# Two Macaron blocks on one core: work at the stage boundaries moved into the last groups of the expert FFN, 23 slot tiles per half computed for 24, ranking moved to the end of attention

## The edit

- Slot tiles: the last group of each half computes 3 tiles for 4, so 23 per half; transposes, stores and buffers keep 24.
- Boundary FFN 1 to attention: normalisation of batch 0, its transposes, its four query/key projections and their splits run between the tiles of groups 9 to 11, in PSUM banks 0 and 1, as do the statistics of two quarters; the decay matrix of the linear attention (small operations on VectorE and ScalarE, a mask on GpSimd) goes from behind FFN 1 to groups 7 and 11 and batches 1 and 3 of attention.
- End of attention: the ranking of FFN 2's first half goes from batches 14 and 15 to the finish behind batch 15, all its scatters behind the last masks; ScalarE's row preparation goes from step 5 of the batch before to steps 0 and 1 of the same batch.
- Boundary FFN 2 to the dense experts: statistics, normalisation, router logits and routing of the first pass (and statistics and half the normalisation of the second) go from 27 units ahead of the loop to groups 8 to 11; residual adds of quarter 0 are put between the last gathers.

```diff
-                for k in range(HALF_T // 2, HALF_T):
+                g.wait_ge(S("f0_pos"), 3)
+                g.wait_ge(S("ea_lo"), PIECES)
+                for k in range(0, HALF_T):
                     f0_scatter(g, n, k)
-                ln_pool(g, s, PARTS - 1)
+                    if k == 5:
+                        p1_low_rows(g, n, HALF_C)
+                        p1_low_rows(g, n, HALF_C + 1)
+                        ln_pool(g, s, PARTS - 1)
...
-            for quarter in range(2):
-                for piece in range(PART_T // 2):
-                    f0_add(g, n, quarter, piece)
+                if k >= HALF_T - PART_T // 2:
+                    f0_add(g, n, 0, k - (HALF_T - PART_T // 2))
+            for piece in range(PART_T // 2):
+                f0_add(g, n, 1, piece)
             if s + 1 < len(stages):
                 ln_pool(g, s + 1, 0)
                 ln_pool(g, s + 1, 1)
+            else:
+                pre_rstd_pool(g, 0)
+                pre_rstd_pool(g, 1)
...
+        def tiles_of(g):
+
+            return CHUNK_T - (g % GROUPS_T == GROUPS_T - 1)
+
+        def tile_of(n, g, k=0):
+
+            a = 2 * n * GROUPS_T + g
+            return a * CHUNK_T + k - a // GROUPS_T
...
-                    if g < last:
+                    if g < last and k < tiles_of(g + 1):
                         if k == 0:
                             pe.wait_ge(S("f0_xT_lo"), G0 + g + 2)
 
-                        pe.wait_ge(S("f0_act"), (G0 + g) * CHUNK_T + k + 1)
+                        pe.wait_ge(S("f0_act"), tile_of(n, g, min(k + 1, tiles_of(g))))
                         up(1 - p, k, e_next[k])
                     if k == 0 and G0 + g > 1:
 
                         pe.wait_ge(S("f0_y"), G0 + g - 1)
                     if k == 1 and g + 2 <= last:
                         turn(g + 2)
-                    down(g, p, k, e[k])
+                    if k < tiles_of(g):
+                        down(g, p, k, e[k])
+                    side_pe(pe, n, g, k)
...
-        FIRST_UNIT = -U1 - 11
+        FIRST_UNIT = -3
...
-            return [(q, u - (q - 1) * U1) for q in (p, p + 1) if 0 <= q < len(PASSES)]
+            return [(q, u - (q - 1) * U1) for q in (p, p + 1) if 0 < q < len(PASSES)]
...
+        def misc(p, o):
+
+            return MISC if p else (0 if o < 10 else ACC)
...
+            for o in range(12, 16):
+                pre_pool(g, 0, o)
...
-                    if b == BATCH - 1 and h == 1:
-                        pe.wait_ge(S("at_v"), BATCH)
-                        f0_route_pe(pe, 2, 6, SEQ)
...
-                    if b == BATCH - 2:
-                        early_route_a(h)
-                    if b == BATCH - 1:
-                        early_route_b(h)
...
             def finish(b, p):
                 queries(b, p, 1)
-                p1_norm(v, s + 1, 1, HALF_C)
-                p1_norm(v, s + 1, 1, HALF_C + 1)
+                v.wait_ge(S("ea_lg"), PIECES)
+                link(v, v.scalar_tensor_tensor(sc0, lg_raw, INV_A, plain["br"][:, :].unsqueeze(1).broadcast_to([P, HALF_T, E0]),
+                                               ALU.mult, ALU.add))
                 divide(b - 1)
+                route_best(v)
+                route_one(v)
                 residual(b - 1)
                 bias_stats(b - 1)
+                p1_norm(v, s + 1, 1, HALF_C)
+                route_totals(v, 2, 6, SEQ)
+                route_before(v)
+                route_tiles(v)
+                route_pos(v, 2)
+                p1_norm(v, s + 1, 1, HALF_C + 1)
+                route_experts(v, 0)
                 for c in (HALF_C, HALF_C + 1):
                     p1_low(v, 1, c)
                 for c in (HALF_C, HALF_C + 1):
...
-                elif b == BATCH - 1:
-                    if h == 0:
-                        g.wait_ge(S("f0_pos"), 3)
-                        g.wait_ge(S("ea_lo"), PIECES)
-                    f0_scatter(g, 1, h)
-                    if h in (4, 6):
-                        p1_low_rows(g, 1, HALF_C + (h - 4) // 2)
...
+        def start_bank(j):
+
+            return 1 - j % 2
+
+        def start_turn(pe):
+            pe.wait_ge(S("at_xn"), 1)
+            for k in range(BATCH_T):
+                ins = pe.transpose(PS[:, 0, k * P:(k + 1) * P], xn[:, 0, k, :], ident[:, :])
+            ins.then_inc(S("at_xT"), 1)
+
+        def start_project(pe, j):
+            if j == 0:
+                split_ready(pe, "wqk", "bqk2")
+                loaded(pe, "ones16")
+                pe.wait_ge(S("at_xl"), 1)
+            elif j > 1:
+                pe.wait_ge(S("at_qk"), j - 1)
+            for i in range(2):
+                ps = PS[:, start_bank(j), i * SEQ:(i + 1) * SEQ]
+                w = slice((2 * QK_ORDER[j] + i) * P, (2 * QK_ORDER[j] + i + 1) * P)
+                pe.matmul(ps, hi["wqk"][:, w], xh, start=True, stop=False)
+                pe.matmul(ps, hi["wqk"][:, w], xl, start=False, stop=False)
+                pe.matmul(ps, lo["wqk"][:, w], xh, start=False, stop=False)
+                ins = pe.matmul(ps, rows2["bqk2"][:, w], const16["ones16"][:, :], start=False, stop=True)
+            ins.then_inc(S("at_qk_ps"), 1)
+
+        def start_high(act):
+            act.wait_ge(S("at_xT"), 1)
+            act.activation(xh, PS[:, 0, 0:SEQ], ACT.Copy).then_inc(S("at_xh"), 1)
+
+        def start_qk_high(act, j):
+            act.wait_ge(S("at_qk_ps"), j + 1)
+            act.activation(qk_hi[:, j, :], PS[:, start_bank(j), :], ACT.Copy).then_inc(S("at_qkh"), 1)
+
+        def start_norm(v, b):
+            normalise(v, xn[:, 0], b * BATCH_T, BATCH_T).then_inc(S("at_xn"), 1)
+
+        def start_low(v):
+            v.wait_ge(S("at_xh"), 1)
+            v.tensor_tensor(xl, PS[:, 0, 0:SEQ], xh, ALU.subtract).then_inc(S("at_xl"), 1)
+
+        def start_qk(v, j):
+            v.wait_ge(S("at_qkh"), j + 1)
+            q = QK_ORDER[j]
+            v.scalar_tensor_tensor(QKr[:, 0, 2 * q:2 * q + 2, :], qk_hi[:, j, :].rearrange("p (u q) -> p u q", u=2),
+                                   plain["neg_qlo" if q < 2 else "neg_klo"][:, :],
+                                   PS[:, start_bank(j), :].rearrange("p (u q) -> p u q", u=2), ALU.mult, ALU.add).then_inc(S("at_qk"), 1)
+
+        def side_pe(pe, n, g, k):
+            if n == 0:
+                if (g, k) == (10, 0):
+                    start_turn(pe)
+                elif (g, k) == (10, 3):
+                    start_project(pe, 0)
+                elif g == 11 and k < 3:
+                    start_project(pe, k + 1)
+            elif (g, k) == (10, 1):
+                pre_pe(pe, 0, -3)
+            elif (g, k) == (11, 0):
+                pre_pe(pe, 0, -1)
+            elif (g, k) == (11, 3):
+                pe.wait_ge(S("f0_y"), 4 * GROUPS_T - 1)
+                pre_pe(pe, 0, 10)
+
+        def side_act(act, n, g, k):
+            if n == 0:
+                if (g, k) == (10, 1):
+                    start_high(act)
+                elif g == 11:
+                    if k < 2:
+                        la_setup_act(act, k)
+                    start_qk_high(act, k)
+            elif (g, k) == (10, 0):
+                pre_act(act, 0, -4)
+                pre_act(act, 0, -3)
+            elif (g, k) == (10, 3):
+                pre_act(act, 0, -1)
+            elif (g, k) == (11, 1):
+                pre_act(act, 0, 3)
+            elif (g, k) == (11, 2):
+                pre_act(act, 1, -4)
+
+        def side_dve(v, n, g, k):
+            if n == 0:
+                if (g, k) == (7, 3):
+                    la_setup_dve(v, 0)
+                elif (g, k) == (8, 3):
+                    f0_stats_dve(v, 0, 0, 0)
+                elif (g, k) == (9, 3):
+                    ln_ready(v, 1, 0)
+                    start_norm(v, 0)
+                elif (g, k) == (10, 2):
+                    start_low(v)
+                elif g == 11:
+                    loaded(v, "neg_qlo", "neg_klo", "bo0")
+                    for j in range(4):
+                        if j < 2:
+                            la_setup_dve(v, j + 1)
+                        start_qk(v, j)
+                        if j == 1:
+                            start_norm(v, 1)
+                    f0_stats_dve(v, 0, 0, 1)
+            elif (g, k) == (8, 2):
+                pre_dve_b(v, 0, -11)
+            elif (g, k) == (8, 3):
+                pre_dve_b(v, 0, -10)
+                pre_dve_b(v, 0, -9)
+            elif (g, k) == (9, 0):
+                pre_dve_a(v, 0, -8)
+                pre_dve_b(v, 0, -8)
+                pre_dve_a(v, 0, -7)
+            elif (g, k) == (9, 1):
+                pre_dve_b(v, 1, -11)
+                pre_dve_b(v, 1, -10)
+            elif (g, k) == (9, 2):
+                pre_dve_b(v, 1, -9)
+                pre_dve_a(v, 1, -8)
+                pre_dve_b(v, 1, -8)
+            elif (g, k) == (9, 3):
+                pre_dve_a(v, 1, -7)
+                pre_dve_a(v, 0, -5)
+            elif (g, k) == (10, 0):
```

(58 more changed lines are left out.)

129 lines of the change are left out of this document (53 added, 76 removed).

## The computation

```python
def layernorm(x): m, v = mean(x), var(x); return (x - m) / sqrt(v + 1e-5)

def ffn0(x):                      # 8 experts, 128 -> 512 -> 128, each token to one expert
    expert = argmax(x @ wr + br)
    y = gelu(x @ w1[e] + b1[e]) @ w2[e] + b2[e]      # for e in range(8)
    return y[expert]              # by one_hot(expert)

def attn0(x):                     # 16 sequences of 256, 16 heads of 8, causal
    q, k, v = split(x @ W_qkv.T + b_qkv)
    return softmax(q @ k.T / sqrt(8) + causal) @ v @ W_o.T + b_o

def attn1(x):                     # linear attention with decay, state 128 x 128
    k = elu(x @ Wk + bk) + 1;  decay = sigmoid(decay_param)
    read_t = q_t @ mem;  mem = decay * mem + k_t v_t^T
    return read @ Wo + bo

def ffn1(x):                      # 32 routed + 8 zero experts, top 6
    scores = softmax(x @ classifier_weight.T)
    idx = top_k(scores + bias, 6);  w = scores[idx] * 2.5
    out = x * sum(w of zero experts)
    for e in range(32):
        gate, up = split(x @ Wgu[e].T);  out += w[e] * (silu(gate) * up @ Wd[e].T)
    return out

x = x + 0.5 * ffn0(layernorm(x))
x = x + attn0(layernorm(x))
x = x + 0.5 * ffn0(layernorm(x))
x = x + 0.5 * ffn1(layernorm(x))
x = x + attn1(layernorm(x))
x = x + 0.5 * ffn1(layernorm(x))
```

## Where the time went without the edit

| what | value |
|---|---|
| time, median of 3 (lowest to highest) | 1356.67 us (1356.15 to 1357.3) |
| profiled execution: its own time / its span | 1357.48 us / 1355.7 us |
| mean granted TensorE clock | 0.949 of full speed |
| PE busy | 1152.2 us, 85% |
| DVE busy | 1021.1 us, 75% |
| ACT busy | 710.8 us, 52% |
| POOL busy | 678.7 us, 50% |
| chain that ended last | PE 55%, DVE 24%, issue 9%, ACT 6%, POOL 5% |
| scatter to sorted_x, L530, POOL, x64 | mean 1112 ns |
| gather from sorted_y, L538, POOL, x64 | mean 989 ns |

### Its profile

The page is one execution under the profiler, slowest core; times in us unless marked ns, Lnnn a source line. Parts: engine busy times, 40 slices in busy tenths (PEclk is TensorE's granted clock), DMA queues, the critical chain, the costliest instruction groups (busy, mean ns, idle before and its releaser), DMA issues.

```text
span 1355.7 us, 27551 instructions
## 1 busy us (share of the span) xinstructions
PE 1152.2 (85%) x9496; PEld 685.6 (51%) x9496; DVE 1021.1 (75%) x2476; ACT 710.8 (52%) x1248; POOL 678.7 (50%) x825
## 2 busy tenths in 40 slices
PE   1169985888988888749995889999999999999998
PEld 1157763555655555437773335444554445545443
DVE  6755655787877878355555988888988988888885
ACT  3233442554666665323333556757667576666665
POOL 5750331653433333551151985656665566565664
PEclk9999995898999999559997999999999999999999
DMA  8232320000000000024121633423433334434354
GB/s 252 93 110 64 89 70 1 24 10 2 2 1 1 2 2 1 20 76 116 33 57 43 143 117 106 120 103 108 119 118 111 109 110 121 109 114 114 131 137 107
DMA packets 90753, 107.35 MB, mean 79 GB/s; under 512 B 13806, under 2 KB 54512, under 8 KB 89980
## 3 DMA queue, kind: packets, MB, share of 16 engines
q1 hardware_dynamic: 85944, 93.51, 23.7%
q0 software_dynamic: 4096, 8.40, 2.3%
q10 hardware_dynamic: 580, 3.68, 0.9%
HBM read 88.76 MB, written 16.78 MB: 78 GB/s over the span
## 4 chain that ended last, share of the span: by engine, by line
PE 55%; DVE 24%; issue 9%; ACT 6%; POOL 5%; SPq 0%; DMA 0%; POOLq 0%; DVEq 0%; ACTq 0%
PE PS L1129 5%; PE PS L1131 5%; PE PS L1130 5%; PE PS L639 3%; PE PS L627 3%; DVE R L1268 2%; PE PS L1152 2%; PE PS L1154 2%; PE PS L1153 2%; PE PS L623 2%; DVE R L1666 2%; PE PS L1459 2%; PE PS L629 2%; PE PS L641 2%; DVE PS L1256 2%
## 5 line engine op out<-in xcount | busy, mean ns | idle before, releaser
L1209 POOL TENSOR_TENSOR R<-R 128x512 f16<-128x512 f32 x256 | 297.0, 1161 | 209.1 <-ACT R L1194 208.6
L1194 ACT ACTIVATE R<-R 128x512 f16<-128x512 f32 x256 | 160.6, 627 | 152.5 <-DVE R L1268 151.6
L1256 DVE SCALAR_TENSOR_TENSOR PS<-PS,R 128x512 f32<-128x512 f32 x256 | 177.1, 692 | 69.9 <-PE PS L1131 47.7
L1268 DVE TENSOR_TENSOR R<-PS,R 128x512 f32<-128x512 f32 x256 | 174.3, 681 | 8.1 <-POOL R L1209 5.0
L1188 ACT ACTIVATE R<-PS 128x512 f32<-128x512 f32 x256 | 150.5, 588 | 54.8 <-PE PS L1131 53.2
L1570 ACT ACTIVATE R<-PS 128x768 f32<-128x768 f32 x128 | 103.4, 808 | 51.1 <-PE PS L1429 49.3
L694 ACT ACTIVATE R<-PS 128x512 f32<-128x512 f32 x96 | 57.3, 597 | 134.1 <-PE PS L629 120.6
L538 POOL DMA_INDIRECT R<-sorted_y,pos x64 | 63.3, 989 | 126.4 <-DMA sorted_y<-R 112.1
L1819 POOL TENSOR_TENSOR carrier<-minus_half 128x1 f32<-128x1 f32 x128 | 26.8, 209 | 192.2 <-ACT R L1570 191.7
L1129 PE MATMUL PS<-XH,wu_hi 128*128 128x512 f16 x256 | 97.7, 382 | 21.4 <-DVE R L1268 21.1
L735 DVE CAST R<-R 128x512 f16<-128x512 f32 x96 | 43.4, 452 | 95.5 <-PE PS L641 88.5
(11 more groups left out here) (308 smaller groups left out, 3191.7 us busy)
## 6 DMA issues: line engine op xcount, KB each, us to landing
R<-routed SPq DMA_DIRECT2D x512, 128.0 KB, 3.0
R<-sorted_x SPq DMA_DIRECT2D x12, 512.0 KB, 5.5
sorted_y<-R SPq DMA_DIRECT2D x24, 256.0 KB, 2.3
R<-in_w SPq DMA_DIRECT2D x2, 2048.0 KB, 8.2
sorted_x<-zeros SPq DMA_DIRECT2D x12, 256.0 KB, 4.8
X<-in_x SPq DMA_DIRECT2D x4, 512.0 KB, 5.0
out<-X SPq DMA_DIRECT2D x8, 256.0 KB, 3.1
sorted_x<-R,pos POOLq DMA_INDIRECT x64, 2.2
```

Of the source, the lines that this page charges most:

```text
L1194: act.activation(h_hi[:, (u - 1) % H_BUF, :], t2[:, (u - 1) % 2, :], ACT.Copy).then_inc(S("f1_hi"), 1)
L1209: g.tensor_tensor(h_lo[:, u % H_BUF, :], t2[:, u % 2, :], h_hi[:, u % H_BUF, :], ALU.subtract).then_inc(S("f1_lo"), 1)
L1256: v.scalar_tensor_tensor(PS[:, 2 + b, :], PS[:, 2 + b, :], INV_A, gate[:, u % G_BUF, :], ALU.mult, ALU.mult)\
L1268: v.tensor_tensor(t2[:, b, :], PS[:, 2 + b, :], w_rows[:, u % W_BUF, :], ALU.mult).then_inc(S("f1_t2"), 1)
```

## Timing with the edit

Faster: a run takes 2.6% less time than it did.

| | before | after |
|---|---|---|
| time, median of 3 (lowest to highest), us | 1356.67 (1356.15 to 1357.3) | 1321.96 (1318.4 to 1323.85) |
| profiled execution, its time / span, us | 1357.48 / 1355.7 | 1323.85 / 1322.1 |
| mean granted TensorE clock | 0.949 | 0.957 |

The ratio is 0.974 with a 95% interval of 0.9706 to 0.9773: 34.7 us less, where 1319 us had been forecast. The three runs after had clocks of 0.957, 0.959 and 0.962 in the order of falling time, 1323.85, 1321.96 and 1318.4 us.

What follows compares the result with a forecast made beforehand. Four places were taken as bound by chains, not by one engine's total: 19 + 9 + 5 + 10 = 43 us, less some 5 for stalls, gives 38 us less. Forecast 1319 us, range 1305 to 1334.

Steps and rivals of the forecast that it cites:

- First boundary: Expert FFN 1 to attention: chained steps move into groups 10 and 11; of 24 us about 19 go, about 5 stay.
- Stalls by the side work: Between FFN splits, where side work is put in order and TensorE waits for it: some 5 us lost.
- strongest way to a slower time: FFN groups: late gathers and adds stop VectorE and TensorE, clock halves, late scatters add 10 us: 1365 us; slower 0.02.
- Tiles: Inside the FFN: one tile less in four half passes, transposes kept, gives about 4 x 2.2 = 9 us.
- Second boundary: FFN 2 to dense experts: normalisation and logits move into groups 8 to 11, routing follows VectorE's last split: about 10 less.
- End of attention: Batches 14, 15 and finish: ranking leaves busy VectorE for its idle time, against later scatters; net 5 us less.
- the 8 us: End of attention: some 26 VectorE operations of about 0.33 us leave the busy part for the idle one, 8 us less.
- the 3 us forecast: Behind attention: scatters behind the last masks on GpSimd make the second FFN's first load come perhaps 3 us later.
- ten scatters of 1.11 us: GpSimd behind the last statistics: some ten of the half's 16 scatters, 1.11 us each, ahead of the second FFN's first load.

## Review

### Why the prediction was right, and where a step of it was wrong

The kernel went from 1356.67 to 1321.96 us, 34.7 less; 1319 was forecast, 38 less.

**Main cause.** Small dependent steps that stood alone between two stages were put between the matmuls of the last groups of the expert FFN. Of the 33.6 us between the spans of the profiled runs (1355.7 and 1322.1), 20.3 are the gap from the last FFN 1 matmul to attention's first score (23.4 to 3.1 us) and 8.4 the gap from the last FFN 2 matmul to GpSimd's first split in the dense experts (21.9 to 13.5). With the first boundary alone put back the kernel took 1339.2 us and the gap was 23.4 us again; with the second alone put back it took 1330.03 us and the gap was 22.0. The dense experts behind it took 610.3 us before and 610.4 after: nothing was given back.

**First boundary: 19 us forecast, 20.3 measured.** The forecast read the chain in which statistics, normalisation, four projections and their splits follow one another at half clock, and left about 5 us of side work on VectorE behind the last matmul. VectorE's first maximum did come 5.2 us behind the last down product (203.89 for 198.7), but TensorE's first score did not wait for it: 3.1 us stayed.

**Stalls by the side work: 5 us forecast, 3.7 measured, all in FFN 1.** Without the side work FFN 1's stretch was 115.5 us, with it 119.2. In FFN 2 it cost nothing that shows: 115.7 us with it and 116.8 without. The forecast's strongest way to a slower time, VectorE and TensorE stopped by waits and a clock that halves in the groups, did not come: TensorE's clock was 1.00 in every window of the changed kernel's groups from 96 to 200 us and from 590 to 698 us.

**Tiles: 9 us forecast, 9.6 measured** (4.7 in FFN 1, 120.2 to 115.5 without the side work, and 4.9 in FFN 2). The forecast took 2.2 us a tile; FFN 2, which computes two tiles less, was 4.9 us shorter. With all 24 tiles computed FFN 2 took 120.6 us again and the kernel 1328.14, 6.2 more.

**Second boundary: 10 us forecast, 8.4 measured.** The routing chain itself stayed nearly as long (from the first reduction to the first split 15.3 us for 16.5); it only began 1.8 us ahead of the last down product (696.39 for 698.2), where before it began 5.4 us behind it (728.86 for 723.5). Its end, 5.78 us from the scaled residual to the first split (5.69 before), was not touched. The chain calls it "issue", but the changed kernel's timeline shows the first tile's own work there: gate and up products on TensorE from 706.66 us on, the first of them 0.43 us apart at a granted clock of 0.50 and the later ones 0.21 at 1.00, then ScalarE and VectorE, and at 711.01 the ScalarE operation that the split at 711.71 waits for.

**End of attention: 5 us forecast, none measured. This is the step that failed.** The two stretches from attention's first score to FFN 2's first up product changed by -0.7 and +1.9 us. The forecast held that some 26 small VectorE operations (the ranking) would leave the busy batches 14 and 15 for a finish in which VectorE is idle, 8 us less, with 3 us paid for late scatters. The step that failed is the 8 us: it counted what leaves the batches and put at nothing what the same operations cost in the finish.
- The idle time was in the wrong place. In the kernel before, VectorE was 0.19 of 6 us busy only at the finish's end (562 to 568 us), and 5.06 of 6 at its beginning (544 to 550); the ranking had to go to the beginning, since the scatters need its result. There it stands in order ahead of a normalisation whose transposes TensorE waits for, in order ahead of the scores for the next exponentials: TensorE waits 2.16 and 4.09 us for it. With the ranking alone put back the two batches that it stands in took 40.8 us for 35.0, and the last batch's exponentials 17.1 us for 22.2. So it was moved from one chain into the next nearly at par: 5.8 us gained, 5.1 lost, 0.7 for the 8 forecast.
- The scatters cost less than the 3 us forecast, by a saving that it had not named. Ten of them, 1.26 us from start to start, now stand between the last statistics and FFN 2's first load, and from these statistics to FFN 2's first up product it takes 26.7 us for 21.8 before, 5 more. But eight of them no longer stand between the masks of the last batch, where, put back, they delayed the last mask by 3.1 us. So the late place cost 1.8 us net: from the last exponential to FFN 2's first up product 36.7 us with ranking and scatters put back, 38.4 with the ranking alone, 38.5 in the changed kernel.

With both put back the kernel took 1320.77 us (1318.59 to 1321.38), against 1321.96 (1318.4 to 1323.85): this part of the change is worth nothing that these runs can measure.

The end of the scatters as the chain shows it, in the changed kernel:

```profile
569.49 0.96 POOL sorted_x L530
570.45 0.30 issue
570.76 2.27 DMA sorted_x<-R,pos
573.04 4.19 DMA R<-sorted_x
578.41 0.61 ACT XH L706
```

Each scatter holds GpSimd 0.96 us and is then 0.30 apart from the next; the last, which starts at 570.76 and holds GpSimd 1.01 us, lands 2.27 us after its start, and only then the load of 4.19 us starts. The forecast counted ten scatters of 1.11 us; they are ten of 1.26. The Trainium skill, page "Perfetto Trace Analysis", section "DMA Instruction — SWDGE (GPSIMD)", says that the profiler ends such an instruction when its descriptors are made and not when the data has moved; the trace agrees: the last scatter ends on GpSimd at 571.77 us and its data land at 573.03, 1.26 us later.

**Not in the forecast: the row preparation.** ScalarE prepares the rows of FFN 2 in four operations per batch; they went from one step of the batch before to two steps of the same batch, with GpSimd's subtraction behind them, and the steady batches (6 to 12) became 20.1 us for 20.4. With it put back they were 20.4 again. That would be 2.1 us in seven batches, but it does not show in the time: in three of the seven TensorE's clock fell, and they took 21.2, 21.2 and 22.3 us. The seven took 142.8 us before and 145.1 after, and with the preparation put back the kernel took 1321.06 us, no more than with it moved. Whether the shorter period brought the falls is open.

**The sum, in the profiled runs.** 38 us forecast; less 6.2 at the end of attention (1.2 lost for 5 gained) and 1.6 at the second boundary; more by 1.3 at the first, 1.3 of smaller stalls, 0.6 of tiles and 0.3 ahead of FFN 1, less 0.1 behind it all: 33.6 us. In the medians, the three parts that gave something cost 17.2, 6.2 and 8.1 us when each was put back alone, 31.5 together for the 34.7 of the whole change. Of the 7.9 us by which terms fell short, 3.5 were made up by terms that came out better; that part of the nearness to the forecast is luck.

### What to carry to other kernels

Small dependent steps that stand between two busy stages can be worth nearly their whole length once they are put into the busy stage, if what they cost there is small: here 20.3 us of gap for 3.7 us of stretch. But before work is moved to an engine's idle time, look at which end of the stretch that idle time lies, and what stands behind the work in that engine's order: busy shares of 7.49 in 8 and 0.19 in 6 us said nothing of the transposes that were to wait for the moved operations. For a change of 0.3 us in a period of 20, read the period in the trace, as a change of clock elsewhere can hide it in the time.

### What the runs showed of the hardware that was not expected

TensorE's clock fell to its lower level (0.50, that is 1.2 of 2.4 GHz) in the middle of steady batches, in which TensorE is 90% busy and in which the instructions are those of the batches around. In the changed kernel (columns as before, the clock is third from the end):

```profile
341.40:343.40 2.00, 1.50 (x21) 1.37 (x19) 1.97 (x6) 1.23 (x4) 0.78 (x2) 1.00 0.04 12
343.40:345.40 2.00, 2.00 (x22) 1.67 (x22) 0.75 (x3) 1.11 (x3) 0.00 (x0) 0.87 0.00 0
345.40:347.40 2.00, 2.00 (x16) 1.24 (x15) 1.45 (x4) 1.59 (x5) 0.78 (x2) 0.50 0.00 0
347.40:349.40 2.00, 2.00 (x16) 1.59 (x16) 1.02 (x2) 1.37 (x3) 0.92 (x3) 0.77 0.00 0
349.40:351.40 2.00, 1.59 (x24) 0.86 (x27) 1.93 (x4) 1.39 (x3) 1.26 (x3) 1.00 0.00 0
...
361.40:363.40 2.00, 1.51 (x29) 0.77 (x22) 1.97 (x6) 1.30 (x2) 0.00 (x0) 1.00 0.03 8
```

Ahead of the fall TensorE was 1.50 of 2 us busy, then 2.00 of 2; by 349.4 the clock was back. The start of the next batch (last line) looks the same, 1.51 of 2 us and then, from 363.5 to 365.5, 2.00 of 2, and there the clock stayed at 1.00. The batch with the fall took 21.2 us for 20.1, and one with a longer fall (0.84 in the mean of 22 us) 22.3. In batches 6 to 12 the six profiled kernels with a period of 20.1 us had 3, 2, 1, 0, 2 and 2 such batches of seven, the two with a period of 20.4 none of fourteen. Whether the denser batch brings the falls, or chance, is open: one profiled run of each kernel doesn't settle it. The three times of the changed kernel follow the mean clock, 1318.4 us at 0.962 and 1323.85 at 0.957, but the clock is not all: with the row preparation put back two runs at 0.961 took 1320.6 and 1325.12 us. So any difference of a microsecond or two between kernels is uncertain.

The Trainium skill, page "TensorE: Matmul & The Clock Gate", section "A second HAM failure mode: psum-queue depth-cycling", tells of a kernel whose TensorE idles briefly between groups of matmuls and whose clock swings between half and full for that. The trace agrees as far as the clock swings between 0.50 and 1.00 without any long wait; no run here shows that the short waits are the reason.
